# Reordering the last batch, the step sizes and the value weights in a four-layer kernel

**Profiler page.** How to read it: one execution, slowest core, us unless ns; L and a number is a source line. 1 busy time by engine, 2 the same in 40 slices (tenths; PEclk the granted TensorE clock), 3 DMA queues, 4 the chain that set the end, 5 groups by cost and what they waited for, 6 DMA issues and landing times.

```text
span 2146.3 us, 29999 instructions
## 1 busy us (share of the span) xinstructions
PE 1807.7 (84%) x8787; PEld 1053.1 (49%) x8787; DVE 1404.4 (65%) x2541; ACT 1115.5 (52%) x1621; POOL 337.9 (16%) x252
## 2 busy tenths in 40 slices
PE   7985999999999999997689999898889795638883
PEld 4652455554555545544455555555364554415551
DVE  4887998898998888884457766845465646211113
ACT  3556999999999999996111111132424141101113
POOL 0000000000000000000112111121314354322222
PEclk9996999999999999999699999999989897869997
DMA  4662222222222222232700210100011101124445
GB/s 107 177 179 75 66 71 68 74 68 68 66 66 67 66 66 67 66 98 64 215 20 11 59 49 10 49 10 10 20 40 35 65 18 57 49 75 99 102 104 168
DMA packets 157437, 152.62 MB, mean 71 GB/s; under 512 B 57095, under 2 KB 127615, under 8 KB 157380
## 3 DMA queue, kind: packets, MB, share of 16 engines
q1 hardware_dynamic: 146468, 134.91, 20.5%
q0 software_dynamic: 10240, 16.95, 3.6%
q10 hardware_dynamic: 672, 0.07, 0.0%
HBM read 97.58 MB, written 54.44 MB: 71 GB/s over the span
## 4 chain that ended last, share of the span: by engine, by line
PE 40%; issue 24%; DVE 16%; ACT 8%; POOL 7%; SPq 2%; DMA 2%; DVEq 1%; POOLq 0%; ACTq 0%
PE banks L1941 7%; PE banks L1886 6%; PE banks L2274 5%; DVE arena L1385 4%; PE banks L2106 3%; DVE arena L1401 3%; PE banks L1899 3%; ACT arena L966 3%; PE banks L2280 3%; POOL x_by_expert L748 2%; PE banks L1910 2%; PE banks L1921 1%; ACT arena L945 1%; PE banks L1820 1%; PE banks L2060 1%
## 5 line engine op out<-in xcount | busy, mean ns | idle before, releaser
L1385 DVE SCALAR_TENSOR_TENSOR arena<-arena,banks 128x1024 f32<-128x1024 f32 x256 | 309.4, 1219 | 52.1 <-ACT arena L966 51.5
L1401 DVE CUSTOM_DVE_ANT_0 arena<-arena,banks 128x1024 f32<-128x1024 f32 x256 | 306.1, 1218 | 26.3 <-PE banks L1941 10.6
L980 ACT ACTIVATE arena<-arena 128x1024 f32<-128x1024 f32 x256 | 291.8, 1144 | 18.7 <-DVE arena L1401 17.1
L1886 PE MATMUL banks<-arena 128*128 128x128 f32 x2048 | 274.0, 277 | 12.7 <-ACT arena L945 6.6
L1941 PE MATMUL banks<-arena 128*128 128x512 bf16 x1024 | 258.4, 383 | 22.3 <-DVE arena L1401 12.5
L966 ACT ACTIVATE arena<-banks 128x1024 f32<-128x1024 f32 x256 | 263.1, 1034 | 18.6 <-PE banks L1921 17.7
L1886 PEld LDWEIGHTS banks<-arena 128*128 128x128 f32 x2048 | 225.4, 141 | 91.6 <-issue 74.4
L2106 PE MATMUL banks<-arena 128*128 128x512 f32 x448 | 211.1, 633 | 17.5 <-ACT arena L1089 7.2
L945 ACT ACTIVATE arena<-banks 128x512 f32<-128x512 f32 x336 | 193.4, 605 | 9.6 <-PE banks L1886 9.6
L2050 PE MATMUL banks<-arena 128*128 128x512 f32 x384 | 174.3, 604 | 8.7 <-DVE arena L1526 6.4
L1941 PEld LDWEIGHTS banks<-arena 128*128 128x128 bf16 x1024 | 85.2, 99 | 170.0 <-DVE arena L1401 78.2
(11 more groups left out here) (229 smaller groups left out, 2542.7 us busy)
## 6 DMA issues: line engine op xcount, KB each, us to landing
arena<-in_L_attn_x SPq DMA_DIRECT2D x16, 512.0 KB, 5.0
arena<-q_planes SPq DMA_DIRECT2D x64, 128.0 KB
arena<-k_planes SPq DMA_DIRECT2D x64, 128.0 KB
q_planes<-arena SPq DMA_DIRECT2D x16, 384.0 KB, 3.0
k_planes<-arena SPq DMA_DIRECT2D x16, 384.0 KB, 4.5
arena<-fq_planes SPq DMA_DIRECT2D x128, 48.0 KB
arena<-q_planes SPq DMA_DIRECT2D x32, 192.0 KB
arena<-k_planes SPq DMA_DIRECT2D x32, 192.0 KB
```

The costliest lines, as they stand in the source:

```text
L980: act.activation(logits[:, u, :], logits[:, u, :], ACT.Exp, scale=-1.0, bias=nmax[:, u:u + 1], accum_out=rsum[:, u:u + 1]).then_inc(exp_ma ...
L1385: dve.scalar_tensor_tensor(out=logits[:, u, :], in0=sn[u % 2], scalar=10.0, in1=bank(2 * (u % 2), 2), op0=ALU.add, op1=ALU.mult).then_inc( ...
L1401: dve.tensor_tensor_reduce(out=logits[:, u, :], in0=logits[:, u, :], in1=bank(2 * (u % 2), 2), scale=1.0, scalar=3.0e38, op0=ALU.add, op1= ...
L1886: last = pe.transpose(bank(4 + part)[:, j * P:(j + 1) * P], logits[:, k, c:c + P], ident)
```

**Old kernel.**

| | before |
|---|---|
| time, median of 3 | 2147.77 us (2142.78 to 2148.99) |
| the profiled execution: time, span | 2147.8 us, 2146.3 us |
| TensorE busy (share of the span) | 1807.7 us (84%) |
| VectorE busy | 1404.4 us (65%) |
| ScalarE busy | 1115.5 us (52%) |
| GpSimd busy | 337.9 us (16%) |
| mean granted TensorE clock | 0.933 |

**Task.**

```python
# block 1: attention; the projections of its start
Q, K, V = (einsum('bsh,nhd->bnsd', x, W) + b for W, b in ((Wq, bq), (Wk, bk), (Wv, bv)))
qq, kq = (einsum('bnsd,ndq->bnsq', T, Wc2q) + bc2q for T in (Q, K))
...
# block 3: a gated scan over the 1024 positions of each batch, then a gelu network
nx = layernorm1(x)
x_proj, gate = split(nx @ in_W + in_b, 2)
mixed = depthwise_conv3(x_proj) + dw_b
dt = softplus(mixed @ dt_W + dt_b)            # the step sizes
bt, ct = tanh(mixed @ b_W + b_b), tanh(mixed @ c_W + c_b)
state = exp(dt * a) * state + dt * bt * mixed   # for each position in turn
y = (ct * state + d_skip * mixed) * sigmoid(gate)
x2 = x + y @ out_W + out_b
out = x2 + gelu(layernorm2(x2) @ f1_W + f1_b) @ f2_W + f2_b
...
# block 4: 8 experts, the best 2 of each token, weighted by a softmax over those 2
```

**Patch.** Value weights: the two loads of Wv go from SyncE's queue to the head of ScalarE's, with a semaphore of their own, and the first tile's value products wait for these alone; the eight loads of Wc2q are issued after ScalarE's first copy, with a semaphore of their own too. Step sizes: in a step with a scan ScalarE computes the step sizes (exp, log) before c's tanh and before the gates' sigmoids, and no longer after them. VectorE's gates leave the middle of the step sizes: they run while the next batch's first norm waits for its power, or directly after the scan's inputs where there is no such norm. Last step: the upward products stand ahead of the count on TensorE, and on GpSimd the power of the last norm stands between the two sets of eight scatters.

```diff
--- before.py
+++ after.py
@@ -55,7 +55,7 @@
 ZEROS = 9216
 LATE = 10560
 W5_IN = 16 * (11 + 8 + 2 * 11)
-W_DMAS = 6 + 4 + 1 + 2 + 8
+W_DMAS = 4 + 4 + 1 + 2
 
 
 def now(per, n, k):
@@ -360,6 +360,8 @@
         fin_out = sem("fin_out")
         s_const = sem("s_const")
         s_w = sem("s_w")
+        s_wv = sem("s_wv")
+        s_wc = sem("s_wc")
         s_fscale = sem("s_fscale")
         passed = sem("passed")
         s_x = [sem("s_x0"), sem("s_x1")]
@@ -448,7 +450,7 @@
             for r in range(2):
                 sp.dma_start(xin[r], x_tok[r]).then_inc(s_x[r], 16)
             for k in range(KD):
-                for dst, src in ((wq, "L0_attn_Wq"), (wk, "L0_attn_Wk"), (wv, "L0_attn_Wv")):
+                for dst, src in ((wq, "L0_attn_Wq"), (wk, "L0_attn_Wk")):
                     sp.dma_start(dst[:, k, :].rearrange("p (h d) -> p h d", h=H),
                                  t[src][:, k * P:(k + 1) * P, :].rearrange("h p d -> p h d")).then_inc(s_w, 16)
             for i, n in enumerate(("L0_attn_bq", "L0_attn_bk")):
@@ -804,9 +806,12 @@
                     send(b - 1, 0)
                 if scan:
                     scan_pool_2(i + r, 1 - r)
+                if not scan:
+                    second_pool_2(i, r)
                 if b >= 1:
                     send(b - 1, 1)
-                second_pool_2(i, r)
+                if scan:
+                    second_pool_2(i, r)
 
             pre_pool(B - 1, 1, lambda: first_pool(0, 0))
             pool.memset(xpad[:, :, 0:1], 0.0).then_inc(prep5, 1)
@@ -859,11 +864,12 @@
 
         @block.scalar
         def _(act):
+            for k in range(KD):
+                act.dma_start(wv[:, k, :].rearrange("p (h d) -> p h d", h=H),
+                              t["L0_attn_Wv"][:, k * P:(k + 1) * P, :].rearrange("h p d -> p h d")).then_inc(s_wv, 16)
             for i in range(2):
                 act.dma_start(bcb[:, i * 64:(i + 1) * 64], t["L0_attn_bc2q"].rearrange("h d -> (h d)").partition_broadcast(P)).then_inc(s_w, 16)
             act.wait_ge(s_const, 4)
-            for h in range(H):
-                act.dma_start(wc[(h % 4) * 32:(h % 4 + 1) * 32, h // 4, h * NQ:(h + 1) * NQ], t["L0_attn_Wc2q"][h]).then_inc(s_w, 16)
             act.wait_ge(s_fscale, 2)
 
             for sems, per in (((s_feat, s_hi, s_mid), 4), ((s_feat_f, s_hi_f, s_mid_f), 1)):
@@ -925,6 +931,8 @@
                         mid_act(*nxt, f)
 
             xT_act(0, 0)
+            for h in range(H):
+                act.dma_start(wc[(h % 4) * 32:(h % 4 + 1) * 32, h // 4, h * NQ:(h + 1) * NQ], t["L0_attn_Wc2q"][h]).then_inc(s_wc, 16)
             act.wait_ge(s_w, 16 * W_DMAS)
             for f in range(4):
                 feat_act(0, 0, f)
@@ -1170,11 +1178,10 @@
                 scaled_act(i, r)
                 if scan:
                     scan_act_1(*nxt)
+                    steps_act(*nxt)
                     scan_act_2(*nxt)
                 if b >= 1:
                     gates_act(b - 1)
-                if scan:
-                    steps_act(*nxt)
                 gelu_act(i, r)
                 if scan:
                     decay_act(*nxt)
@@ -1590,8 +1597,6 @@
                 dve.wait_ge(act_a, now(13, n, 7))
 
                 then(dve.scalar_tensor_tensor(out=l, in0=z, scalar=-1.0, in1=z, op0=ALU.mult, op1=ALU.min))
-                if n >= 2:
-                    gates(n - 2)
                 dve.wait_ge(act_a, now(13, n, 11))
                 then(dve.scalar_tensor_tensor(out=dt, in0=z, scalar=0.0, in1=l, op0=ALU.max, op1=ALU.add))
                 dve.wait_ge(pool_a, now(4, n, 1))
@@ -1707,10 +1712,11 @@
                     top_second(b - 1)
                 if scan:
                     scan_dve(*nxt)
-                elif b >= 1:
-                    gates(b - 1)
+                last_gates = lambda: gates(b - 1) if b >= 1 else None
                 if first:
-                    first_dve(i + 1, r)
+                    first_dve(i + 1, r, beside=last_gates)
+                else:
+                    last_gates()
                 if scan:
                     states_dve(*nxt)
                     gate_dve(*nxt)
@@ -1860,10 +1866,12 @@
                         project_pe(*nxt, f)
 
             xT_pe(0, 0)
+            pe.wait_ge(s_wv, 16 * KD)
+            values_pe(0, 0)
             pe.wait_ge(s_w, 16 * W_DMAS)
-            values_pe(0, 0)
             for f in range(4):
                 project_pe(0, 0, f)
+            pe.wait_ge(s_wc, 16 * H)
             with pe.Fori(0, B - 1) as b:
                 for r in range(2):
                     step1_pe(b, r)
@@ -2211,6 +2219,7 @@
                     first_pe(*nxt)
                 if not scan:
                     second_pe(i, r)
+                    up_pe(i, r)
                 if b >= 1:
 
                     if scan:
@@ -2226,7 +2235,8 @@
                         pe.wait_ge(top6, (TOP_A + TOP_B) * (b - 1) + TOP_A + 2)
                     scan_pe_1(*nxt)
                     scan_pe_2(*nxt)
-                up_pe(i, r)
+                if scan:
+                    up_pe(i, r)
                 down_pe(i, r)
                 if scan:
                     mix_pe(*nxt)
```

**Forecast.** The kernel moves from engine to engine, so each place is bounded by what ends last there. About 5 us (opening), 15 (scan steps) and 6 (last step) sum to 26, taken as 24: 2124 us, 2116 to 2136.

**After the run.** The edit saved 1.0% of the run time.

| | before | after |
|---|---|---|
| time, median | 2148.22 us (4 runs, 2142.78 to 2148.99) | 2125.51 us (4 runs, 2120.45 to 2126.47) |
| ratio, 95% interval | | 0.9895 [0.9876, 0.9914] |
| the profiled execution: time, span | 2147.8 us, 2146.3 us | 2125.96 us, 2124.4 us |
| TensorE / VectorE busy | 1807.7 / 1404.4 us | 1804.0 / 1411.2 us |
| ScalarE / GpSimd busy | 1115.5 / 337.9 us | 1121.9 / 334.6 us |

A forecast was written before the change was run, and what follows sets the result against it.

The forecast's parts named there:

- The opening: First tile: value products start at about 10.5 to 12.5 instead of 16.31; about 5 us leave the path.
- the step by which the projections behind them would then find their weights: Opening, TensorE: once value products start earlier, the projections behind them find their weights; part of the about 5 us.
- The step sizes: Three scan steps: step sizes in ScalarE's gaps end before upward products need a bank; 2.1 + 1.9 = 4 us a step.
- The second step, the term that was mis-sized: Second scan step: next norm's power, holding 16 scatters back, comes with the step sizes, about 7 us earlier.
- The last step: Last batch: upward products start 6 us earlier, the count moves into the wait for the last gelu; 6 us.
- The way in which it could have turned: Later tanh and gates delay each step, eight late scatters end the stage: loses about 5 us, 2153; slower 0.02.
- What was given back: Whole kernel: some of the 26 us sum may be given back, so 24.

**Why the prediction was right.**

**The whole.** Forecast were 2124 us, 2116 to 2136; measured 2125.5, from 2148.2. The main cause of the gain is that engines wait less at three places, and each place was run alone against the kernel before: the step sizes with the gates give 11 to 13 us (ratio 0.9941), the last step's two moves 5 to 6 us (0.9972), the loads of the opening 5 us (0.9976). The parts add up: 1.11% in sum, 1.05% together. That the total came within 1.5 us is in part luck: the opening gave 1.4 us more than forecast and the second step 3.3 us less.

**The opening.** The forecast was about 5 us, since the value products waited for loads that they don't need. They came from 16.31 to 8.01, further than thought, but the step by which the projections behind them would then find their weights was wrong: the last small load is issued only 0.8 us earlier than before (12.53 against 13.31), TensorE waits 1.75 us for it, and the first projection comes 6.4 us earlier. With the loads' change alone the kernel took 2139.3 us instead of 2143.7, and its profiled span was 6.3 us shorter. The wait taken off the value products was set in front of the projections; the gain is that the 6.0 us of value products now lie inside it. So the amount was nearly met by another way than the one that was reasoned.

**The step sizes.** Forecast were 4 us a step: 2.1 us in which TensorE stood idle ahead of an upward product, and 1.9 us by which its next 16 records ran slow. In the second of the three steps 7 us were forecast instead, for a reason that stands below. 3.9, 3.7 and 3.7 came. ScalarE waited 2.32 us for each projection and idled, while the exp, the log and two table loads stood behind its last one and held up the first gelu; now they stand in those gaps. Both terms show in the second step: its products from the count to the last upward product took 38.5 us at a granted clock of 0.96 (0.81 in the last 8.8 us, behind the idle time), and now take 34.8 us at 1.00. That this order is the cause was run alone: with VectorE's gates left where they were the kernel took 2135.3 us against 2143.7.

**The second step, the term that was mis-sized.** 7 us were forecast there, because the power of the next norm (GpSimd's), and with it sixteen scatters (GpSimd's DMAs of rows to the experts), would come with the step sizes; 3.7 came. The step sizes were indeed 7 us earlier than the entry into the step alone made them (16.2 against 9.1), but they now met GpSimd's addition of the residual: VectorE's first instruction on them took 5.27 us instead of 2.29. It ended 2.14 us after GpSimd's addition did, as if it had begun only then. With that addition moved ahead, into idle time of GpSimd, the instruction took 2.29 us again, the power came 3.0 us earlier, and the whole kernel took 2118.4 us; 2.3 us of that came in this step, and 4.6 us from the same collision in the scan ahead of stage 4's steps. The Trainium skill has this as a rule (SBUF — State Buffer, "Who interferes with whom"): a VectorE instruction with two SBUF inputs contends with a GpSimd instruction that reads SBUF, the ports that they share are an exclusive lock, and the order of issue decides which of the two is blocked. The trace agrees: the VectorE instruction reads two tiles, it was second by 0.68 us, and its 5.27 us are the 3.13 us that were left of GpSimd's addition and 2.14 us more, where alone it takes 2.29.

**The last step.** Forecast were 6 us, and 5.8 came: the upward products start 2.4 us behind the end of the step's first transposes instead of 8.4 us, and the count that stood ahead of them lies in the wait for the last gelu. The way in which it could have turned, late scatters that hold up the end, was real: with the power put back behind all sixteen scatters it started at 1842.84 instead of 1837.30, and the kernel took 2131.8 us instead of 2125.5. The upward products' place needs the power's.

**What was given back.** 2 us were allowed for it, without a reason. The trace shows 1.5 us lost in stages 1 to 3 and 1.0 us behind the second step, both where TensorE was granted the lower clock (1.2 GHz) more than before: 0.94 instead of 1.00 in one stretch of 15 us in stage 3, and 0.52 instead of 0.68 in the 7 us from the start of the logits, which took 6.77 us instead of 4.77. Nothing in the change touches stage 3, and the loss there is not shown to be the change's: the kernel with ScalarE's order alone, which is the kernel before up to stage 4, lost the same 1.7 us there (0.89 instead of 1.00 in 15 us), and the kernel with the last step's moves alone, which is the kernel before up to the last step, lost it some 85 us later. Why 0.4 and 0.7 us came back elsewhere is not shown.

**What to carry to other kernels.**

Work that fills an engine's gaps is free only if its results don't start something that collides elsewhere: ask of each result that comes earlier which instruction uses it first, and what the neighbouring engine does at that moment. When products are moved ahead of a count, follow the count's users (here the scatters, and the norm's power behind them in the same engine's program) and move what would be caught. And look for the same collision in the kernel before: an instruction whose duration differs between two places of one program (here, in the kernel before, 5.27 us ahead of the steps and 2.29 in them) points to one without an experiment.

**What the runs showed of the hardware.**

- A VectorE instruction on two tiles of 128 x 2048 float32 took 2.29 us alone and 5.25 to 5.27 us when GpSimd's addition of the same size (3.81 us) had begun 0.7 us ahead of it; GpSimd's addition kept its 3.81 us. The other way round, GpSimd's product of 128 x 1024 took 3.68 us instead of 2.38 when VectorE's scan of that size (2.29 us) had begun 0.76 us ahead of it.
- ScalarE loaded a table not once but twice more in the second and third step: one for c's tanh behind the log (1626.90) and one more for the gates' sigmoids right behind that tanh (1630.33), although the sigmoids followed the tanh without a load in the kernel before. So the set that was loaded for the tanh behind the log can't have held the sigmoid, while the set in use before held both. Each load took 1.28 us. In the second step these loads are hidden: TensorE's products beside them ran for 34.69 of 34.80 us.
- The granted clock moves single stretches by 1 to 2 us where nothing in the program differs: with the last step's change alone, the trace was 2.7 us ahead of the kernel before at 1250 us and 1.0 us ahead at 1300, both before the first changed instruction ran; from 1273 to 1283 us its granted clock was 0.83, where the kernel before had 1.00 in the same work.
